# The gate of a state-space block made in the convolution stage instead of behind the scans

### What does this kernel compute?

```python
xz = x @ in_proj_w.T                       # 96 -> 2 x 192 channels
xc, z = jnp.split(xz, 2, axis=-1)
xc = xc.transpose(0, 3, 1, 2)
xc = lax.conv_general_dilated(xc, conv_w, (1, 1), 'SAME', feature_group_count=d, ...)   # 3x3, nine taps
xc = jax.nn.silu(xc + conv_b[None, :, None, None])
...                                        # four directional scans over xc: y
y = (y - mu) * lax.rsqrt(var + 1e-05) * out_norm_w + out_norm_b
y = y * jax.nn.silu(z)                     # the gate
return y @ out_proj_w.T                    # added to x; attention and a feed-forward follow
```

### What was edited?

z is projected and its silu taken in phase 1, chunk by chunk beside the convolution, and stored in a new tensor `gates` in the chip's memory, 192 x 4096 floats. Phase 3 loads it in four segments in place of making it, and its loads stand in another order. TensorE does two taps of nine (it did three), VectorE seven (six).

```diff
-def phase1(nc, a, xs, rows, dts, keep):
-    PE_TAPS = 3
+def phase1(nc, a, xs, rows, dts, gates, keep):
+    PE_TAPS = 2
     DVE_TAPS = 9 - PE_TAPS
+        gate = [keep["arena"][0:HALF, 3 * L:4 * L], keep["arena"][0:HALF, 0:L]]
+        def gate_chunks(j):
+            return {NCH - 2: (NCH - 2, NCH - 1), NCH - 1: ()}.get(j, (j,))
@@ phase 1, sync, for every segment c
                     sp.dma_start(xs[0, ...], by_rows[:, t, c * SEG:(c + 1) * SEG]).then_inc(stored, 16)
+                sp.wait_ge(gate_out, 2 * CT * (c + 1))
+                for t in range(CT):
+                    sp.dma_start(gates[t * HALF:(t + 1) * HALF, c * SEG:(c + 1) * SEG], gate[t][:, c * SEG:(c + 1) * SEG]).then_inc(gate_stored, 16)
@@ phase 1, scalar
+            def take_gate(e):
+                for t in range(CT):
+                    act.wait_ge(gate_mm, e * CT + t + 1)
+                    nc.scalar.activation(gate[t][:, e * CH:(e + 1) * CH], pmix[0:HALF, t, :], ACT.Silu, bias=z_bias[:, t:t + 1]
+                                         ).then_inc(gate_out, 1)
                 if AHEAD + j < NCH:
                     take_projection(AHEAD + j)
+                for e in gate_chunks(j):
+                    take_gate(e)
@@ phase 1, tensor
+            def project_gate(e):
+                if e == 0:
+                    pe.wait_ge(folded, 2)
+                for t in range(CT):
+                    pe.wait_ge(proj_out, CT * (min(AHEAD + e, NCH - 1)) + t + 1)
+                    need(pe, gate_out, CT * (e - 1) + t + 1)
+                    nc.tensor.matmul(pmix[0:HALF, t, :], w_z[:, t, :], x[:, e * CH:(e + 1) * CH], start=True, stop=True
+                                     ).then_inc(gate_mm, 1)
                 if j + 2 < UNITS:
                     convolve(j + 2)
+                for e in gate_chunks(j):
+                    project_gate(e)
@@ phase 3, sync
-            load_x(0)
             load_y(0)
-            load_x(1)
             for dst, src in ((norm[:, :, :], a["norm"]), (wo[:, :, :], a["wo"])):
                 sp.dma_start(dst, src).then_inc(w_loaded, 16)
+            load_gate(0)
             load_y(1)
+            load_x(0)
+            load_gate(1)
             for e in range(2, NSEG):
-                load_x(e)
                 load_y(e)
+                load_x(e - 1)
+                load_gate(e)
+            load_x(NSEG - 1)
@@ phase 3, gpsimd
-                    pool.wait_ge(silu_done, CT * (e + 1))
+                    if e % 2 == 0:
+                        pool.wait_ge(gate_loaded[e // 2], 16 * CT)
@@ phase 3, scalar
-            nc.scalar.preload_act_table(ACT.Silu)
-            for e in range(NCH):
-                for t in range(CT):
-                    act.wait_ge(z_mm, CT * e + t + 1)
-                    nc.scalar.activation(gate[:, t, cols(e)], pz[:, t, :], ACT.Silu, bias=keep["z_bias"][:, t:t + 1]
-                                         ).then_inc(silu_done, 1)
@@ phase 3, tensor
-            for e in range(NCH):
-                if e % 2 == 0:
-                    pe.wait_ge(x_loaded[e // 2], 16)
-                for t in range(CT):
-                    need(pe, silu_done, CT * (e - 1) + t + 1)
-                    nc.tensor.matmul(pz[:, t, :], keep["w_z"][:, t, :], xin[:, cols(e)], start=True, stop=True).then_inc(z_mm, 1)
```

More of the change, by code:

```diff
@@ L69, in kept_tiles @@
     return {
-        "w_z": sb("w_z", [C, CT, HALF]),
-        "z_bias": sb("z_bias", [HALF, CT]),
         "ident": sb("ident", [128, 128]),
@@ L96, in phase1 @@
         w_z_raw = sb("p1_w_z_raw", [C, CT, HALF])
+        w_z = sb("p1_w_z", [C, CT, HALF])
+        z_bias = sb("p1_z_bias", [HALF, CT])
         wx = sb("p1_wx", [HALF, CT, 2 * DTS])
@@ L147, in phase1 @@
         proj_out = sem("p1_proj_out")
+        gate_mm = sem("p1_gate_mm")
+        gate_out = sem("p1_gate_out")
+        gate_stored = sem("p1_gate_stored")
         conv_mm = sem("p1_conv_mm")
@@ L220, in _ @@
             sp.wait_ge(cols_stored, 16 * CT)
+            sp.wait_ge(gate_stored, 16 * UNITS)
             sp.wait_ge(stored, 16 * (UNITS + NSEG + 1 + 2))
@@ L252, in _ @@
             nc.vector.tensor_scalar(w_in[:, :, :], w_in_raw[:, :, :], gn[:, 0:1], None, ALU.mult).then_inc(folded, 1)
-            nc.vector.tensor_scalar(keep["w_z"][:, :, :], w_z_raw[:, :, :], gn[:, 0:1], None, ALU.mult).then_inc(folded, 1)
+            nc.vector.tensor_scalar(w_z[:, :, :], w_z_raw[:, :, :], gn[:, 0:1], None, ALU.mult).then_inc(folded, 1)
             dve.wait_ge(bias_mm, 1)
             nc.vector.tensor_copy(in_bias[:, :], pmix[0:HALF, 3, 0:CT]).then_inc(bias_done, 1)
-            nc.vector.tensor_copy(keep["z_bias"][:, :], pmix[0:HALF, 3, CT:2 * CT]).then_inc(bias_done, 1)
+            nc.vector.tensor_copy(z_bias[:, :], pmix[0:HALF, 3, CT:2 * CT]).then_inc(bias_done, 1)
             dve.wait_ge(late_loaded, 16 * LATE)
@@ L331, in take_dt @@
                     act.wait_ge(cols_stored, 16 * CT)
+                if n == 4:
+                    act.wait_ge(gate_stored, 16 * UNITS)
                 whole = dt_tiles[o * ZQ + q]
@@ L355, in _ @@
             act.wait_ge(pad_zeroed, 2)
-            act.wait_ge(bias_done, 1)
+            act.wait_ge(bias_done, 2)
             for e in range(AHEAD):
@@ L397, in project @@
                     need(pe, proj_out, n - 1)
+                    if e >= AHEAD:
+                        need(pe, gate_out, CT * (e - AHEAD - 1) + t + 1)
                     nc.tensor.matmul(pmix[0:HALF, n % 2, :], w_in[:, t, :], x[:, e * CH:(e + 1) * CH], start=True, stop=True
                                      ).then_inc(proj_mm, 1)
+            def project_gate(e):
[6 more added lines that the diff above has]
+                                     ).then_inc(gate_mm, 1)
             def convolve(j):
@@ L418, in make_rows @@
                 if rows_bank(e) < 2:
-                    pe.wait_ge(proj_out, CT * NCH)
+                    pe.wait_ge(gate_out, CT * NCH)
                 else:
@@ L855, in late_weights, with phase3 @@
     }
-def phase3(nc, a, late, ytok, keep, x1, rstd, att):
+def phase3(nc, a, late, ytok, gates, keep, x1, rstd, att):
     LAST = 7
@@ L883, in phase3 @@
         xh = sb("p3_xh", [128, 2, 4, C + 1])
-        pz = ps("p3_pz", [HALF, CT, CH])
         pnorm = ps("p3_pnorm", [HALF, CT, CH])
@@ L895, in phase3 @@
         cast = sem("p3_cast")
-        z_mm = sem("p3_z_mm")
-        silu_done = sem("p3_silu_done")
+        gate_loaded = [sem(f"p3_gate_loaded_{e}") for e in range(NSEG)]
         y_done = sem("p3_y_done")
@@ L947, in load_x, with load_gate @@
                 sp.dma_start(xin[:, part], a["xT"][:, part]).then_inc(x_loaded[e], 16)
-            load_x(0)
+            def load_gate(e):
+                part = slice(e * SEG, (e + 1) * SEG)
+                for t in range(CT):
+                    sp.dma_start(gate[:, t, part], gates[t * HALF:(t + 1) * HALF, part]).then_inc(gate_loaded[e], 16)
             load_y(0)
-            load_x(1)
             for dst, src in ((norm[:, :, :], a["norm"]), (wo[:, :, :], a["wo"])):
                 sp.dma_start(dst, src).then_inc(w_loaded, 16)
+            load_gate(0)
             load_y(1)
+            load_x(0)
+            load_gate(1)
             for e in range(2, NSEG):
-                load_x(e)
                 load_y(e)
+                load_x(e - 1)
+                load_gate(e)
+            load_x(NSEG - 1)
             for name in LATE:
@@ L1425, in build @@
     ytok = nc.dram_tensor("ytok", [2, L, DI], FP32).ap()
+    gates = nc.dram_tensor("gates", [DI, L], FP32).ap()
     whole = ExitStack()
@@ L1429, in build @@
         keep = kept_tiles(sb, sem)
-        phase1(nc, a, xs, rows, dts, keep)
+        phase1(nc, a, xs, rows, dts, gates, keep)
         phase2(nc, xs, rows, dts, ytok, keep)
@@ L1435, in build @@
         late = late_weights(sb)
-        phase3(nc, a, late, ytok, keep, x1, rstd, att)
+        phase3(nc, a, late, ytok, gates, keep, x1, rstd, att)
         phase4(nc, late, keep["ident"], x1, rstd, att, out)
```

### Where does the old version spend its time?

The page is one execution under the profiler, slowest core; times in us unless marked ns, Lnnn a source line. Parts: engine busy times, 40 slices in busy tenths (PEclk is TensorE's granted clock), DMA queues, the critical chain, the costliest instruction groups (busy, mean ns, idle before and its releaser), DMA issues. The chain is left out here.

```text
span 1388.4 us, 40931 instructions; the slowest of 8 cores (1374.2 to 1388.4 us)
## 1 busy us (share of the span) xinstructions
PE 1006.6 (73%) x17694; PEld 759.3 (55%) x17694; DVE 1117.4 (80%) x993; ACT 957.1 (69%) x1375; POOL 1045.9 (75%) x372
## 2 busy tenths in 40 slices
PE   4984027787878878787788777697777778564676
PEld 2331026675767766676666666575665656322364
DVE  3880059999999999999899999999899999225677
ACT  2447028797878888797788879788888889332124
POOL 0000059999999999999999999999999999024204
PEclk9998558999999999999989999999999999865766
DMA  3129986655556565746666585657647650580001
GB/s 70 45 61 294 266 179 142 148 119 140 127 115 152 123 152 117 165 116 139 121 143 156 140 157 141 163 137 158 154 112 155 147 125 14 109 151 0 1 1 46
DMA packets 140698, 173.51 MB, mean 125 GB/s; under 512 B 98694, under 2 KB 108646, under 8 KB 139238
## 3 DMA queue, kind: packets, MB, share of 16 engines
q1 hardware_dynamic: 139654, 160.41, 51.3%
q10 hardware_dynamic: 864, 10.49, 2.4%
HBM read 135.71 MB, written 35.13 MB: 123 GB/s over the span
## 5 line engine op out<-in xcount | busy, mean ns | idle before, releaser
L679 POOL TENSOR_TENSOR u<-dtx,reps 128x2048 f32<-128x2048 f32 x192 | 875.9, 4587 | 11.5 <-DMA reps<-rows 11.1
L727 DVE TENSOR_TENSOR_SCAN arena<-dA,state,u 128x1024 f32<-128x1024 f32 x288 | 656.7, 2331 | 35.5 <-POOL u L679 28.7
L803 PE MATMUL pT<-ident,arena 128*128 128x128 f32 x3072 | 480.4, 304 | 139.6 <-DVE arena L727 65.4
L752 ACT ACTIVATE dA<-dt,Aneg 128x1024 f32<-128x1024 f32 x384 | 431.8, 1125 | 167.5 <-DVE arena L727 139.0
L803 PEld LDWEIGHTS pT<-ident,arena 128*128 128x128 f32 x3072 | 403.8, 197 | 203.0 <-ACT hT L758 99.9
L758 ACT ACTIVATE hT<-pT 128x512 f32<-128x512 f32 x768 | 418.1, 595 | 45.4 <-PE pT L803 44.4
L816 PE MATMUL ybank<-hT,arena 128*32 128x64 f32 x12288 | 282.3, 229 | 121.4 <-ACT hT L758 93.7
L816 PEld LDWEIGHTS ybank<-hT,arena 128*32 128x32 f32 x12288 | 204.5, 114 | 190.0 <-ACT hT L758 128.2
L727 DVE TENSOR_TENSOR_SCAN arena<-dA,u 128x1024 f32<-128x1024 f32 x96 | 213.6, 2271 | 63.6 <-POOL u L679 59.1
L668 POOL TENSOR_TENSOR dtx<-dt,x 128x1024 f32<-128x1024 f32 x48 | 114.4, 2383 | 173.1 <-DMA x<-xs 173.1
L709 DVE TENSOR_TENSOR arena<-pmask,ccol 128x512 f32<-128x512 f32 x128 | 80.7, 671 | 0.8 <-PE ybank L816 0.8
(11 more groups left out here) (137 smaller groups left out, 593.8 us busy)
## 6 DMA issues: line engine op xcount, KB each, us to landing
reps<-rows SPq DMA_DIRECT2D x256, 256.0 KB, 7.7
dt<-dts SPq DMA_DIRECT2D x96, 256.0 KB, 4.8
x<-xs SPq DMA_DIRECT2D x96, 256.0 KB, 4.6
ytok<-yout SPq DMA_DIRECT2D x192, 64.0 KB, 3.4
dts<-arena ACTq DMA_DIRECT2D x4, 2048.0 KB, 28.2
yprev<-ytok SPq DMA_DIRECT2D x96, 64.0 KB, 3.6
xs<-p_by_rows SPq DMA_DIRECT2D x8, 384.0 KB, 3.0
xs<-arena SPq DMA_DIRECT2D x2, 1536.0 KB, 12.7
```

The source lines that it names most:

```text
L679: nc.gpsimd.tensor_tensor(u[:, P % UP, :, :], dtx2[:, X % 2, :].unsqueeze(1).broadcast_to([128, 2, SEG]), reps[:, rep_slot(step, j), :, :] ...
L727: nc.vector.tensor_tensor_scan(h[:, G % HQ, np, turn], dA[:, U % 2, turn], u[:, U // 2 % UP, U % 2, turn], state[:, col:col + 1] if step % ...
L752: nc.scalar.activation(dA[:, U % 2, :], dt2[:, X % DT_RING, :], ACT.Exp, scale=keep["Aneg"][:, col:col + 1]).then_inc(exp_done, 1)
L803: last = nc.tensor.transpose(pT[:, n % 2, m * 128:(m + 1) * 128], quad[:, 4 * b + m:NP * SEG:TB], keep["ident"][:, :])
```

### How fast was the old version?

| | us |
|---|---|
| median of 3 runs | 1392.54 (1391.78 to 1393.27) |
| the profiled execution | 1390.19, span of its slowest core 1388.4 |
| spans of the eight cores | 1374.2 to 1388.4 |
| VectorE busy | 1117.4 (80%) |
| GpSimd busy | 1045.9 (75%) |
| TensorE busy | 1006.6 (73%) |
| ScalarE busy | 957.1 (69%) |
| 1215 to 1250 us: TensorE, ScalarE busy; DMA engines' share | 22.05, 12.02; 0.82 |
| 45 to 65 us: TensorE, VectorE, ScalarE busy; DMA share | 18.32, 18.26, 6.70; 0.18 |

### What did the forecast say?

VectorE's taps were taken to bound the convolution stage and the loads the stage behind the scans. The terms +4 and -11 gave -7 us, so 1385.5 us, 1375 to 1392 in 8 of 10 cases.

### Faster or slower?

The edit hardly moved the run time (+0.4%).

The change made the kernel slightly slower: 1400.09 us in the median of 17 runs (1393.35 to 1410.42), beside 1394.51 us of the kernel before in 17 runs beside them (1389.71 to 1401.85). The ratio is 1.004, with a 95% interval of 1.0021 to 1.0059, so about 5.6 us were lost where 7 were forecast to be won. What follows therefore goes by stages and by means over the cores.

What follows compares the result with a forecast made beforehand.

Steps and rivals of the forecast that it cites:

- The seventh tap: Convolution stage: VectorE takes seven taps, 9.1 us a unit, 73 us for eight, ending about 103.7 us; +4 us.
- the stage behind the scans: After the scans: the first normalisation's wait goes, then the loads bind; -10 to -12 us.
- the gate's matmuls and silus fit beside VectorE on both engines: Convolution stage: z's matmuls and silus run beside VectorE; the scans' start shifts by 4 us and no more.
- The stores: Convolution stage: the gate's 3.1 MB of stores leave while the DMA engines are little used.
- The wait of 24.40 us: Behind the scans: the first normalisation's wait for ScalarE, which first takes all z chunks, until 1242.59 us; claimed to go.
- the fourth segment of y: Behind the scans: last y load, behind 9.4 MB at 170 GB/s, lands near 1254 us; statistics near 1256 us.
- The rival named beforehand: Cold TensorE and more loads leave 3 us won behind the scans; in-order queues cost the convolution 8 us: 1397 us; slower 0.11.

### Why was the prediction wrong?

**The measured outcome and its main cause.** The kernel went from 1394.51 to 1400.09 us (ratio 1.004, 1.0021 to 1.0059). The main cause of the loss is z's work in the convolution stage, which cost 12.1 us: with z's matmuls and silus left out, and the 3.1 MB of gate stores kept, the kernel took 1389.22 us, ratio 0.9953, and the scans started 12.5 us sooner. The seventh tap, put alone into the kernel before, cost 5.6 us (1.004). The kernel without z work and the kernel before with only the seventh tap moved differ by another 12.1 us (1.004 less 0.9953), which is what the stage behind the scans gave back, apart from a scans' start 1.7 us sooner. So +5.6 +12.1 -12.1; the three are differences along one chain of kernels, so that they add up is no proof of them. The stage times are: the forecast had the scans start 4 us later and the stage behind them 11 us shorter, and they started 17.6 us later (6.8 of it with the seventh tap alone) and the stage was 13.4 us shorter.

**The step that failed: "the gate's matmuls and silus fit beside VectorE on both engines".** By busy time they do: in 45 to 65 us of the kernel before ScalarE was busy for 6.70 us of 20, and TensorE gave up a tap of 1.7 us a unit for z's 1.9 us. What failed is that idle time was taken for room, without following the lists. The new work closed a loop between two lists that are worked through in order. ScalarE's silu of unit j+1 stands behind the silu of z of chunk j; that waits for z's matmul on TensorE; that stands behind the convolution of unit j+2; and that waits for ScalarE's silu of unit j, which frees the buffer. One turn is 2.1 us of silus, 3.6 of convolution, 1.9 of z, 0.6 until the second z silu is through and 1.2 of copies for the scans: 9.4 us, where VectorE's unit takes 9.1 us. The silus that the trace shows at 88.72 and 98.18 us are 9.46 us apart; with the convolution at the lower clock, from 76.14 to 88.72 us, it was 12.6 us. With the third tap put back on TensorE, which lengthens the loop to 11.2 us by the same sum, the silus were 11.18 us apart, and VectorE had a seventh less to do and yet ended 7.4 us later. In the changed kernel the loop is hardly longer than VectorE's unit, and it moved VectorE's last tap by only 1.4 us (104.5 us, and 103.1 without z work). Before the change there was no such loop, since what ScalarE copied for the scans had been made by TensorE a pass earlier.

The end of the stage is where most was lost, because two chunks of z stand there ahead of the last silu in ScalarE's list, and their matmuls behind other work for the scans in TensorE's: ScalarE waited 7.29 us for the first of them, and the last silu started 10.8 us after VectorE's last tap on the slowest core, 10.0 us on the mean of the cores. Before, it started at once (97.9 against 97.8 us), and without z work too.

The Trainium skill, "PSUM — Partial Sum Buffer", section "Engine vs sequencer instructions", says that the queues of ScalarE, VectorE and GpSimd are strict FIFO and that TensorE starts its matmuls in program order. The trace agrees: ScalarE idled until 107.59 us in front of a silu of z, while the convolution's silu behind it had its input ready from 103.91 us on.

About half of these 10.0 us is TensorE's clock, which the forecast of this stage left out. In the last 14 us in front of the last silu the granted clock was 0.50 to 0.53 on the slowest core, the level of 1.2 GHz, and eight passes of z took 6.86 us instead of about 3.8. From the scans' inputs to the end of z TensorE took 13.5 us there on the mean of the cores. With each chunk's z matmul moved ahead of the convolution, the same work in the same order took 7.6 us on every core, at the full clock: 5.9 us less, which leaves an estimated 4 of the 10.0 us to the lists alone. In that kernel the last silu started right behind the last tap, which itself came 3.6 us later, the scans started 7.0 us sooner and the kernel's ratio fell from 1.004 to 1.0. A second comparison is within one kernel, the changed one with the third tap back on TensorE: on the one core that kept the full clock the last silu came 5.7 us behind the last tap, and 10.4 us behind it on the seven others. Why the clock fell in one order of the list and not in the other isn't shown. A kernel with the silus of z's last two chunks behind the last silu of the convolution wasn't run.

**The seventh tap, said to cost 4 us.** The mechanism held: VectorE ran almost without pauses, 9.1 us a unit, and ended at 103.91 us where 103.7 was forecast. The cost was 5.6 us, since the kernel before ended its taps at 97.8 us on the mean of its cores, and the forecast started from one core that ended at 99.69.

**The stores, said to be free.** Right: without z work but with all its stores the last silu came right behind the last tap, and the scans started 1.7 us sooner than in the kernel before with the seventh tap alone (148.4 against 150.1 us).

**The stage behind the scans, said to give 10 to 12 us.** Near in size: 13.4 us by the profiles before and after, and 10.4 us by the runs (the 12.1 us above less the 1.7 us of the earlier start). The wait of 24.40 us went, as forecast, but the way to the size was wrong, so that its nearness is partly luck. The forecast had the fourth segment of y bind, landing 55.7 us into the stage, and took the row at 1265.98 us for its first statistics; that row belongs to the second half of the third segment, and those of the fourth started at 1275.18 us. The loads moved 216 GB/s in the first 37.5 us and not the 170 reckoned with. What bound first is another in-order list, with loads that came earlier in the queue: GpSimd's first gate product stands behind the add for the third segment of y, which waited 9.11 us for its loads. It ran 37.5 us into the stage, where before it ran 49.4 us into it (1247.73 less 1198.33), and that is 11.9 of the 13.6 us that this core won. From that product to the end it took 139.0 us, and 140.7 before.

**The rival named beforehand** had the stage behind the scans win only 3 us, by a lower clock, and the convolution stage lose 8. Its second half, in-order lists, was the mechanism that came, with twice that loss (17.6 us to the scans' start, the seventh tap and the clock included); its first half didn't come. That its 1397 us lie near the measured 1400.09 is luck: both halves were too small, and the errors cancel. The granted clock did fall there, to 0.50 in the first 37.5 us, but little of TensorE's work lies in that stretch (5.77 us busy).

**What stays open.** The scans' stage, which isn't changed, was 5.3 us longer in the profile after on the mean of the cores, and 1058.8 to 1059.4 us in the profiles of the other three kernels that can be compared, against 1052.3 before. Most of this looks like a difference of the one profiled execution of the kernel before: its eight cores took 1382.4 us on their mean, 3.9 us less than the mean of the cores over 24 runs of that kernel (1386.3). The kernel without z work was profiled in a typical run (1380.1 us on the mean of the cores, as over its 10 runs) and had 1058.8 us in the scans' stage. In which stage the 3.9 us lie wasn't measured, so this isn't shown, and some 1.4 us would be left even so.

### What carries over to other kernels?

Idle time on an engine is room for new work only if no work behind it in that engine's list is on the path. Before work is moved into a stage, follow one turn: who waits in which list for whom, and whether the new pair of producer and consumer stands in the same pass; if it does, let the consumer take what was made a pass earlier, or put the producer ahead of what waits for the consumer. And price a moved piece at its place: the last pass of a stage has nothing behind it to hide in, and the last silu came 10.0 us late behind the two pieces of z there, at the lower clock, while the six single ones before had moved VectorE's last tap by 1.4 us (104.5 against 103.1 without them).

### What did the runs show of the hardware?

In the changed kernel VectorE's normalisation of four tiles took 1.25 us when GpSimd was idle and 5.51 us where it ran into GpSimd's gate products and adds (the row at 1267.34 us, and those of GpSimd at 1266.01, 1268.31 and 1270.09 us). The Trainium skill, "SBUF — State Buffer", section "Who interferes with whom", says that `tensor_scalar` can take the port pair that VectorE shares with GpSimd, and that whoever comes second waits for the whole instruction. The trace agrees: three instructions of GpSimd, of 2.34, 1.81 and 2.35 us, ran from 1266.01 to 1272.44 us, no longer than where VectorE was elsewhere, and VectorE's four, begun at 1267.34 us, were through at 1272.85 us, 0.4 us behind them.

TensorE fell to the lower clock in a stage in which it was busy for four fifths of the time: 8.04 us of the 10 us up to 90 us with a mean of 0.77, 7.86 of the next 10 with 0.92, and then 10.00 of 10 us at 0.50, with no wait longer than 2 us in between. With z's matmuls moved ahead of the convolution it was busy for 16.70 of the 20 us up to 100 us on the slowest core, and had the full clock behind them (1.00 from 97.70 to 105.40 us), as all other cores did.
